# Constants set at the start, separate banks for row 0's projections, and rotated rows spread part by part

## The diff under test

Three groups of edits. (1) The constants of `val`, of the first `q_t` and `k_t` buffers and of `pads` (now one tile for all stages) are set by VectorE at the start of setup; `q_t` and `k_t` buffers 1 and 2 are copied from buffer 0 by four 1 MB DMAs which ScalarE issues in blocks 2 to 5 of the first `experts`; `clear` and the GpSimd fills of `pads` are gone. (2) The five projections of row 0 go to five different PSUM banks, and VectorE reads row 0's k from PSUM. (3) Each of the three parts is written to its own piece of `kept` as soon as it is split off, in a layout whose rows read back are 8 KB long, and spread before the next part; the six DMAs that place the maxima become two. Lines that only renumber a semaphore or reorder `neg_p` are left out.

```diff
@@ -163,7 +163,7 @@
     x2 = dram("x2", (OUT_ROWS, D))
-    kept = [[dram(f"kept{n}{k}", (P, 3, L), BF16) for k in range(2)] for n in range(2)]
+    kept = [[dram(f"kept{n}{k}", (3, DH, H, L), BF16) for k in range(2)] for n in range(2)]
     sorted_rows = [dram(f"sorted{n}", (SORTED_ROWS, ROW)) for n in range(2)]
...
@@ -357,6 +357,16 @@
                                    .then_inc(score_done, 1)
+
+                        for k in range(3):
+                            dve.memset(val[k][:], 0.0).then_inc(val_set, 1)
+                        dve.memset(q_t[0][:].bitcast(F32), 0.0).then_inc(rows_set, 1)
+                        dve.memset(k_t[0][:].bitcast(F32), TWO_ONES).then_inc(rows_set, 1)
+                        dve.wait_ge(val_set, 3)
+                        for k in range(3):
+                            by_head = val[k][:, 0:TPB * H * NV].rearrange("p (j h d) -> p j h d", j=TPB, d=NV)
+                            dve.memset(by_head[:, :, :, DH:DH + 1], 1.0).then_inc(val_set, 1)
+                        dve.memset(pads[:, :, 0:2 * D], 0.0).then_inc(rows_set, 1)
 
...
@@ -433,11 +443,6 @@
-        def fill_pads(pool, pads, ready):
-
-            pool.memset(pads[:, :, 0:2 * D], 0.0).then_inc(ready, 1)
-            pool.iota(pads[:, :, 2 * D].bitcast(I32), [[P, pads.shape[1]]], base=T, channel_multiplier=1).then_inc(ready, 1)
-
         def send_pads(queue, part, rows, pads, pads_known, pads_out):
...
@@ -662,13 +666,14 @@
-                        fill_pads(pool, pads, pad_ready)
+                        pool.iota(pads[:, :, 2 * D].bitcast(I32), [[P, pads.shape[1]]], base=T, channel_multiplier=1)\
+                            .then_inc(pad_ready, 1)
                         hold(pool, w_in, 48, passed)
                         for n in range(2):
                             pool.tensor_copy(wide[:, n].rearrange("p j (r d) -> p j r d", d=DH),
                                              rot[:, :, n * DH:(n + 1) * DH].unsqueeze(2).broadcast_to((P, TPB, H, DH)))\
                                 .then_inc(wide_ready, 1)
-                        hold(pool, pad_ready, 3, passed)
+                        hold(pool, pad_ready, 2, passed)
 
...
@@ -678,22 +683,6 @@
                         pool.sem_inc(passed, 1)
-
-        def clear(pool, i):
-
-            if i < 0:
-                for k in range(3):
-                    pool.memset(val[k][:], 0.0).then_inc(val_set, 1)
-                hold(pool, val_set, 3, passed)
-                for k in range(3):
-                    by_head = val[k][:, 0:TPB * H * NV].rearrange("p (j h d) -> p j h d", j=TPB, d=NV)
-                    pool.memset(by_head[:, :, :, DH:DH + 1], 1.0).then_inc(val_set, 1)
-            if i < 5:
-                k = (i + 1) // 2
-                if i % 2:
-                    pool.memset(q_t[k][:], 0.0).then_inc(rows_set, 1)
-                else:
-                    pool.memset(k_t[k][:].bitcast(F32), TWO_ONES).then_inc(rows_set, 1)
 
...
@@ -837,7 +826,12 @@
                             last.then_inc(hid_ready, 1)
+                            if n == 0 and isinstance(i, int) and 1 < i < RING:
+                                of, k = ((q_t, 1), (q_t, 2), (k_t, 1), (k_t, 2))[i - 2]
+                                act.dma_start(of[k][:], of[0][:]).then_inc(rows_out, 16)
                         over_blocks(act, RING, relu, 0)
+                        if n == 0:
+                            act.wait_ge(rows_out, 64)
 
...
@@ -845,14 +839,7 @@
                                                     res[:, k % RING, :], None).then_inc(out_sent[k % RING], 16)
-                        if n == 0:
-                            clear(pool, -1)
-
-                        def send_and_clear(i, k):
-                            send(i, k)
-                            if n == 0 and isinstance(i, int) and i < RING:
-                                clear(pool, i)
-                        over_blocks(pool, 0 if n else RING, send_and_clear, 0)
+                        over_blocks(pool, 0, send, 0)
                         for k in range(RING):
...
@@ -958,14 +944,23 @@
-                    e.wait_ge(proj_ready, PROJ * b + 2 * k + 2)
-                    o.mark(e.tensor_tensor(by_cos[k][:], raw_t[k][0][:], turn_t[0][:], ALU.mult))
-                    o.run(e.tensor_tensor(by_sin[k][:], raw_t[k][1][:], turn_t[1][:], ALU.mult))
+                    raw = raw_t[k]
+                    if b == 0 and k == 1:
+                        raw = p_s
+                        e.wait_ge(proj_done, 3)
+                    else:
+                        e.wait_ge(proj_ready, PROJ * b + 2 * k + 2)
+                    o.mark(e.tensor_tensor(by_cos[k][:], raw[0][:], turn_t[0][:], ALU.mult))
+                    if b == 0 and k == 1:
+                        e.wait_ge(proj_done, 4)
+                    o.run(e.tensor_tensor(by_sin[k][:], raw[1][:], turn_t[1][:], ALU.mult))
                     o.run(e.tensor_tensor(rest[k][:], by_cos[k][:], by_sin[k][:], ALU.add))
-                    need(e, parts_out[k], 16 * b)
+                    need(e, parts_out[k], 16 * PARTS * b)
                     o.run(e.tensor_copy(parts[k][:, 0, :], rest[k][:]))
+                    e.sem_inc(parts_ready[k], 1)
                     o.run(e.tensor_tensor(rest[k][:], rest[k][:], parts[k][:, 0, :], ALU.subtract))
                     o.run(e.tensor_copy(parts[k][:, 1, :], rest[k][:]))
+                    e.sem_inc(parts_ready[k], 1)
                     o.run(e.tensor_tensor(rest[k][:], rest[k][:], parts[k][:, 1, :], ALU.subtract))
...
@@ -975,18 +970,21 @@
-                    hold(queue, parts_ready[k], b + 1, passed)
                     hold(queue, s_done, GH * STEPS * (b - 2), passed)
                     to = (q_t, k_t)[k][b % 3]
                     order = ((0, 0, 0, 1, 1, 2), (0, 1, 2, 0, 1, 0))[k]
                     hold(queue, rows_in[k], 192 * (b - 1), passed)
-                    queue.dma_start(kept[b % 2][k], parts[k][:]).then_inc(parts_out[k], 16)
-                    hold(queue, parts_out[k], 16 * (b + 1), passed)
-                    kept_rows = kept[b % 2][k].rearrange("(a g d) s t -> a s d g t", a=2, d=DH)
-                    for a in range(2):
+                    for part in range(PARTS):
+                        hold(queue, parts_ready[k], PARTS * b + part + 1, passed)
+                        by_row = kept[b % 2][k][part]
+                        queue.dma_start(by_row.rearrange("d g t -> g d t"), parts[k][:, part, :]).then_inc(parts_out[k], 16)
+                        hold(queue, parts_out[k], 16 * (PARTS * b + part + 1), passed)
                         for n in range(6):
-                            at = a * SLOT + n * DH
-                            queue.dma_start(to[at:at + DH, :, :], kept_rows[a, order[n]]).then_inc(rows_in[k], 16)
+                            if order[n] == part:
+                                for a in range(2):
+                                    at = a * SLOT + n * DH
+                                    queue.dma_start(to[at:at + DH, :, :], by_row[:, a * PAIRS:(a + 1) * PAIRS, :])\
+                                        .then_inc(rows_in[k], 16)
 
...
@@ -997,11 +995,10 @@
                             hold(sp, negT_ready, 2 * b + part + 1, passed)
-                            for k in range(PARTS):
-                                for a in range(2):
-                                    row = a * SLOT + MROW + k
-                                    sp.dma_start(q_t[b % 3][row:row + 1, 4 * part:4 * part + 4, :],
-                                                 neg_t[part][8 * k + 4 * a:8 * k + 4 * a + 4, :]).then_inc(neg_in[part], 16)
+                            for a in range(2):
+                                row = a * SLOT + MROW
+                                sp.dma_start(q_t[b % 3][row:row + PARTS, 4 * part:4 * part + 4, :],
+                                             neg_t[part][4 * PARTS * a:4 * PARTS * (a + 1), :]).then_inc(neg_in[part], 16)
 
...
@@ -1067,8 +1063,6 @@
                         def row(b, par, half, valid, c):
-                            if c == B + 1:
-                                fill_pads(pool, pads, pad_ready)
                             if valid(c - 2) or valid(c + 2):
...
@@ -1234,19 +1228,22 @@
+                            p_proj = p_b if b else (p_b, p_a, p_s[0], p_s[1], p_o)[i]
                             act.wait_ge(proj_done, PROJ * b + i + 1)
                             if i == 4:
                                 need(act, o_done, STEPS * (b - 2))
+                                if b == 0:
+                                    act.wait_ge(rot_step0, 2)
                                 act.activation(by_head(val[b % 3])[:, :, :, 0:DH],
-                                               p_b[:].rearrange("p (j h d) -> p j h d", j=TPB, d=DH), ACT.Copy)\
-                                   .then_inc(proj_ready, 1)
```

(56 more changed lines are left out.)

## What the kernel has to compute

```python
x = x + attn_a(layernorm(x))     # what is left of it: x[b, L-1-i] at the 128 tokens with the highest router score
x = x + moe(layernorm(x))        # 8 experts, each token to the argmax of its centroid products
x = x + attn_b(layernorm(x))
x = x + moe(layernorm(x))        # the same weights again

# attn_b
q, k, v = split(x @ w_qkv.T)                     # (16, 512, 16, 8) each
q, k = q * cos + rot(q) * sin, k * cos + rot(k) * sin
out = softmax(q @ k.T / sqrt(8)) @ v             # 16 rows x 16 heads, 512 x 512
y = out @ w_out.T
```

## The kernel as it stood

| | |
|---|---|
| time, median of 3 runs (lowest, highest) | 1481.59 us (1480.83, 1483.22) |
| profiled execution's own time | 1482.0 us |
| its span in the trace | 1479.7 us |
| mean granted TensorE clock | 0.893 of full speed |
| TensorE busy (matmul) | 1203.0 us, 81% |
| VectorE busy | 1123.5 us, 76% |
| ScalarE busy | 897.8 us, 61% |
| GpSimd busy | 662.6 us, 45% |
| DMA | 92186 packets, 107.04 MB |

### Profiler output for the unedited kernel

How to read it: one execution, slowest core, us unless ns; L and a number is a source line. 1 busy time by engine, 2 the same in 40 slices (tenths; PEclk the granted TensorE clock), 3 DMA queues, 4 the chain that set the end, 5 groups by cost and what they waited for, 6 DMA issues and landing times. The chain is left out here.

```text
span 1479.7 us, 32861 instructions
## 1 busy us (share of the span) xinstructions
PE 1203.0 (81%) x8239; PEld 623.9 (42%) x8240; DVE 1123.5 (76%) x3348; ACT 897.8 (61%) x2012; POOL 662.6 (45%) x772
## 2 busy tenths in 40 slices
PE   5246379994379989989989989999999988839998
PEld 4135369992012223323323323323322322229998
DVE  6898476663388898898899889889889887136665
ACT  3257335561007777777777777777777777705555
POOL 3127775554144234535635635534544521154555
PEclk7555589996559999999999999999999999958999
DMA  8022423330332233133123123223323210023332
GB/s 243 0 84 103 132 74 100 103 101 26 71 65 58 40 64 80 43 53 90 56 53 87 57 65 69 67 58 66 72 54 66 67 44 7 18 73 99 102 103 81
DMA packets 92186, 107.04 MB, mean 72 GB/s; under 512 B 12523, under 2 KB 77348, under 8 KB 92068
## 3 DMA queue, kind: packets, MB, share of 16 engines
q1 hardware_dynamic: 77984, 76.79, 22.3%
q0 software_dynamic: 10752, 26.30, 5.3%
q10 hardware_dynamic: 3332, 2.56, 0.7%
HBM read 61.74 MB, written 43.07 MB: 71 GB/s over the span
## 5 line engine op out<-in xcount | busy, mean ns | idle before, releaser
L1123 DVE TENSOR_REDUCE neg<-p_max 128x1 f32<-128x512 f32 x1024 | 679.2, 682 | 123.4 <-PE p_max L1344 122.4
L1259 ACT ACTIVATE prob<-p_s 128x512 f32<-128x512 f32 x1024 | 563.0, 599 | 239.7 <-PE p_s L1316 232.1
L1344 PE MATMUL p_max<-k_t,q_t 48*128 48x512 bf16 x1024 | 336.4, 397 | 62.0 <-DVE neg L1123 36.4
L1316 PE MATMUL p_s<-q_t,k_t 64*128 64x512 bf16 x1024 | 334.2, 385 | 28.7 <-ACT prob L1259 27.4
L1330 PE MATMUL p_o<-prob,val 128*32 128x512 f32 x2048 | 273.4, 605 | 10.5 <-ACT o_t L1265 9.5
L837 ACT ACTIVATE hid<-p_hid,pack 128x128 f32<-128x128 f32 x576 | 164.2, 368 | 171.5 <-PE p_hid L797 171.5
L1344 PEld LDWEIGHTS p_max<-k_t,q_t 48*128 48x128 bf16 x1024 | 71.8, 94 | 387.5 <-DVE neg L1123 337.5
L797 PE MATMUL p_hid<-xn_t,w_blk 128*128 128x128 f32 x1152 | 157.1, 281 | 4.6 <-DVE w_blk L752 2.5
L806 PE MATMUL p_res<-w_sb,hid 128*128 x1152 | 156.3, 279 | 1.4 <-DVE res L764 1.1
L752 DVE COPY w_blk<-w_sb 128x512 f32 x144 | 74.7, 519 | 103.2 <-PE p_hid L797 78.9
L797 PEld LDWEIGHTS p_hid<-xn_t,w_blk 128*128 128x128 f32 x1152 | 144.4, 197 | 5.6 <-DVE w_blk L752 3.2
(11 more groups left out here) (225 smaller groups left out, 1548.0 us busy)
## 6 DMA issues: line engine op xcount, KB each, us to landing
x_blk<-sorted SPq DMA_DIRECT2D x144, 128.5 KB, 2.0
q_t<-kept SPq DMA_DIRECT2D x192, 64.0 KB
kept<-parts SPq DMA_DIRECT2D x31, 384.0 KB, 2.7
k_t<-kept SPq DMA_DIRECT2D x180, 64.0 KB
xb<-x SPq DMA_DIRECT2D x16, 256.0 KB, 3.8
xr<-x SPq DMA_DIRECT2D x16, 256.0 KB, 3.2
q_t<-neg_t SPq DMA_DIRECT2D x192, 4.0 KB
sorted<-pads SPq DMA_DIRECT2D x2, 1028.0 KB, 7.1
```

The source lines that it names most:

```text
L1123: dve.tensor_reduce(neg[:, j, 2 * g + a:2 * g + a + 1], max_bank(n)[:], AX.X, ALU.max, negate=True)\
L1259: act.activation(prob[s % 2][:, k, :], p_s[k % 2][:], ACT.Exp, scale=SCALE)\
L1316: pe.matmul(p_s[k % 2][:], k_t[b % 3][rows, h // 2, t * P:(t + 1) * P], q_t[b % 3][rows, h // 2, :], start=True, stop=True).then_inc(s_don ...
L1344: pe.matmul(max_bank(n)[:], q_t[b % 3][rows, g, j * P:(j + 1) * P], k_t[b % 3][rows, g, :], start=True, stop=True).then_inc(max_done, 1)
```

## Forecast, written ahead of the run

The prediction saw two stretches losing time on the path that sets the end, with VectorE's reductions pacing the steady rows. It summed 1481.6 - 7 - 10 + 1.5 to about 1466 us, range 1457 to 1475.

## Timing with the edit

The edit cost 0.85% of the run time.

The changed kernel takes 1493.90 us (median, 1492.32 to 1499.17), the kernel before in the same runs 1482.24 us: a ratio of 1.0085, 95% interval [1.0065, 1.0105]. It is slower by some 12 us. The profiled execution has a span of 1490.6 us, 10.9 us more than before.

What follows compares the result with a forecast made beforehand.

Steps and rivals of the forecast that it cites:

- the steady rows should not move: In the steady rows of `attention`: no change in time, since VectorE's reductions set their pace.
- the way to a slower time that the prediction named: Steady rows: six write-and-wait round trips instead of two make maxima late, 2 us in each of 16 rows; slower 0.07.
- The memsets go, so I take 7 us: First blocks of the first expert stage: without GpSimd memsets lengthening VectorE's weight copies, TensorE waits less, saving 7 us.
- Some 10 us: Before row 0's first maximum: earlier sine product and part-by-part writes and reads together save some 10 us.
- The first half of the step: Before row 0's first maximum: separate PSUM banks and VectorE reading PSUM directly start the sine product 3.7 us earlier.
- The second half: From writing k's parts to row 0's first maximum, 18.8 us: half saved, 9 us, less 2 us for q's queue.
- 1 to 2 us: At the start, VectorE's memsets delay the statistics or GpSimd's constants by an estimated 1 to 2 us.

## Afterwards

### Why the prediction was wrong

**The main cause.** The spread of the rotated rows part by part made the kernel slower, in two ways, both in the 16 rows of `attention`. With one write, one wait and one signal for all three parts, and everything else of the change kept, the kernel took 1485.9 us instead of 1493.9, 1.0012 times the kernel before [0.9999, 1.0025], and the time from the first to the last reduction of the maxima fell from 867.2 to 855.0 us (854.2 before).

**The step that failed: "the steady rows should not move".** They were held to run at VectorE's pace, with the transfers behind it. The 16 rows moved by 13.0 us, the steady ones from 54.0 to 54.7 us each, and rows 1 and 2, just behind row 0, by 3.1 and 1.4 us. VectorE did go on setting the pace, but the matmuls that it reads now waited for late transfers, and its short copies were lengthened by GpSimd.

- *The round trips.* A row's q and k now take six writes, each followed by a wait and by reads of what it wrote, one after another in one queue, and each write after the first stands behind the reads of the piece ahead of it. In one steady row the last reads went out 3.2 us before the last reduction ended (657.16 against 660.4 us) and TensorE waited 1.07 us for them at the next row's start. With the three pieces written together and one wait, signals kept, they went out almost 10 us ahead and 6.7 us of the rows came back. This is the way to a slower time that the prediction named, at 2 us in each row and 32 us in all; with the three waits alone (extra signals taken away) the rows lost 9.4 us. That its 1497 us (its own terms give 1498) lie near the measured 1493.9 is luck: a loss more than three times too large stood there against 15.5 us of gains that did not come.
- *The signals.* This way was not thought of at all. To signal each part, GpSimd raises a count between two steps of the rotation, and its next step comes after 0.26 instead of 0.18 us. Three such signals lie ahead of the point in the row at which VectorE copies four token numbers, so GpSimd's cast stands about 0.24 us later there. The copy ends when the cast does; it took 502 ns in the median instead of 248, VectorE's next cast 0.32 us instead of 0.24, and a steady row about 0.35 us more. In the kernel before, two more signals for each of q and k and nothing else cost 4.4 us of the rows and gave 1488.06 us, 1.0026 times [1.0012, 1.0041].

The Trainium skill ("SBUF — State Buffer", section "Who interferes with whom") states that VectorE's copies and casts can need the port pair that they share with GpSimd, and that whoever issues second "fully blocks" until the first is done. The trace agrees: with the signals alone added to the kernel before, the copy began 0.16 us into a GpSimd cast of 0.61 us and ended 0.02 us after it.

**"The memsets go, so I take 7 us": the size was off.** The memsets did hold VectorE's weight copies, and they went. But the stage gained 2.0 us, 1.5 at its end after a start 0.5 us later. The term lacked a price for the four 1 MB copies that put the constants in place, although the prediction saw them run beside the block loads. Counted in matmuls missing between 200 and 240 us, the stretch lost 8.5 us with the memsets (285 of 362) and 6.7 us with the copies (301 of 362). Issued five blocks apart instead of in four blocks in a row the copies still cost some 7 us, and the stage ended at 340.2 us, no earlier. Both of the first two losses hold a fall of TensorE's granted clock to its lower level (1.2 GHz), a mean of 0.66 of full speed from 205 to 210 us, after TensorE had been busy for 4.20 us (memsets) and 3.52 us (copies) of the 5 us ahead; the prediction's 7 us counted it in without saying so.

**"Some 10 us" before row 0's first maximum: none of it came.** Row 0's first maximum came 0.45 us earlier, but the stage before it ended 1.5 us earlier, so the way itself became 1.0 us longer (the same way differs by 0.9 us between two kernels that have it in common). The first half of the step held, and more: counted from the end of the stage the sine product came 5.5 us earlier, not 3.7, since the matmuls of the projections now follow each other 1.7 us apart. The second half failed, where 18.8 us from write to maximum were halved because two of twelve reads were left after the last part. The 24 reads of 64 KB themselves fill most of that time, whenever the last part is ready. In the kernel before, 19.4 us pass from the first read of q (373.3 us) to the first maximum, and in 16.8 of them packets of these reads were under way; with one wait in the changed kernel it was 19.4 of 21.8 us (373.14 to 394.94), though k was ready 4.7 us earlier. Part by part the reads start 7 us earlier, at 366.0 us, but the second and third piece are written behind them and read only 9.6 and 7.1 us after, so that 19.0 us of packets are spread over 26.3 us. In neither case does the time at which k's last part is ready decide.

The Trainium skill ("DMA: Bandwidth & Descriptors", section "Why a DMA increments its semaphore by 16 and not by 1") says that a transfer runs on the largest number of engines up to 16 that divides the slowest dimension on both sides, which is 8 for these reads of 8 rows. The trace agrees: while the changed kernel's row 0 was read back, eight of these reads' packets were under way at once in the median, and between 370 and 376 us, where hardly anything else moves, the mean busy share of the 16 engines is 0.54.

**"1 to 2 us" for the memsets in setup: 0.5 us in the changed kernel.** VectorE's first statistics came 4.1 us later (11.61 instead of 7.52 us), but the first block load of `experts` only 0.5 us later (187.82 instead of 187.36). In the five other kernels with this setup it came at 187.80 to 188.82 us, 0.4 to 1.5 us later, so the term was hardly mis-sized.

**Not in the sum:** the stretch from the last reduction to the end became 1.6 us shorter. The other kernels with the change have it at 230.9 to 232.5 us, against 230.5 in the changed kernel and 232.1 before, so this may be scatter.

**What the miss is made of.** The prediction's terms add up to -15.5 us and the span moved by +10.9: of these 26.4 us, 13.0 lie in the rows, 11.0 on the way to row 0's first maximum and 4.0 up to the end of the first expert stage, and the end gave 1.6 back.

### What to carry to other kernels

Before a transfer is cut into pieces with a wait each, count the round trips of its queue in a steady turn of the pipeline and look at when the last piece is issued: here six round trips filled 35 of 55 us and moved the last read from more than 10 us ahead of the turn's end to 3 us. A pipeline's first turn gains from finer pieces only if it waits for data to be ready; where the transfers themselves fill the time, it doesn't. And a signal is an instruction: on an engine whose work VectorE's short copies have to wait out, a shift of a quarter of a microsecond at the wrong place cost 0.35 us in a steady turn here, so compare two kernels instruction by instruction, not engine by engine.

### What the runs showed of the hardware that was not expected

- A write of 128 KB landed within 2.5 us of its issue on a quiet queue (issued 363.56, its reads issued from 366.04 us), and after about 9.6 us behind 12 reads of 64 KB on two queues (368.20 to 377.77 us).
- Rows of 8 KB were no faster to read than rows of 1 KB: 21.8 us from first read to first maximum with one wait, against 19.4 us in the kernel before.
- A VectorE copy of four numbers in each partition lasted between 160 and 753 ns in one execution of the changed kernel. In the steady rows it lasted 160 ns where it came ahead of GpSimd's cast and some 500 ns where it came 0.11 to 0.14 us into it.
- Four copies of 1 MB within SBUF cost a stage whose TensorE is otherwise busy throughout (20.00 of 20 us) some 1.7 us each (about 7 us in all), together or apart; together they held the mean busy share of the DMA engines at 1.0 from 200 to 210 us.
